# Layer 1's weights loaded early and from two queues, and tile 0's results added by VectorE

### Which function is being tuned?

```python
h = _layernorm(x) * (1 + ca) + sa
x = x + ga * _L0_attn_ref(h, WQ, WK, WV)              # banded softmax attention, width 64
h = _layernorm(x) * (1 + cb) + sb
x = x + gb * _L0_ffn_ref(h, Wr, br, W1, b1, W2, b2)   # top 2 of 16 experts: 128 -> 512 (relu) -> 128
...
h = _layernorm(x) * (1 + ca) + sa
x = x + ga * _L1_attn_ref(h, W_qkvb, W_o, ln_g, ln_b) # q, k, v, beta: 128 -> 3 x 1024 + 16; W_o: 1024 -> 128
h = _layernorm(x) * (1 + cb) + sb
x = x + gb * _L1_ffn_ref(...)                         # top 2 of 16 experts, and a shared expert (sw1, sw3, sw2)
```

### Which lines change?

`late` no longer holds `lnB`, which gets memory of its own. `load_layer1` is gone. Its small loads (14 DMAs, `lnB`'s two among them) are issued by SyncE directly behind the last `b2B` row, ahead of the zero rows. Its big ones are issued by ScalarE in layer 0's slots 6, 13, 20 and 27, behind the ReLU of the slot before: `Wqkvb` in three parts of 1024 columns (the last with 16 more), then `Wo`. Tile 0's two results are added by VectorE, not by GpSimd.

```diff
-        late = sb("late", [P, 4 * HD + NH + 2 * D])
+        late = sb("late", [P, 4 * HD + NH + 64])
+        lnB = sb("lnB", [P, 2, D])
-        lnB = late[:, 4 * HD + NH:4 * HD + NH + 2 * D].rearrange("p (k d) -> p k d", k=2)
...
-            def load_layer1():
-                sp.dma_start(Wqkvb[:, :], WqkvbT).then_inc(ld_l1, 16)
-                sp.dma_start(Wo[:, :, :], WoT.rearrange("(c p) d -> p c d", p=P)).then_inc(ld_l1, 16)
-                for k, w in enumerate((ln_g, ln_b)):
-                    sp.dma_start(lnB[:, k, :], all_row(w, D)).then_inc(ld_l1, 16)
...
+            for k, w in enumerate((ln_g, ln_b)):
+                sp.dma_start(lnB[:, k, :], all_row(w, D)).then_inc(ld_l1, 16)
+            for k, (w, b) in enumerate(((sw1, sb1), (sw3, sb3))):
+                sp.dma_start(sw13[:, k, :], w).then_inc(ld_l1, 16)
                 for c, (a, m) in enumerate(SC):
+                    sp.dma_start(sb13[0:m, k, c:c + 1], b[a:a + m].rearrange("(p a) -> p a", a=1)).then_inc(ld_l1, 16)
+            for c, (a, m) in enumerate(SC):
+                sp.dma_start(sw2s[0:m, c, :], sw2[a:a + m, :]).then_inc(ld_l1, 16)
+            a, m = SC[-1]
+            sp.dma_start(sw2s[m:m + 1, len(SC) - 1, :], sb2.rearrange("(a n) -> a n", a=1)).then_inc(ld_l1, 16)
...
-                    load_layer1()
...
             def add_results(t, b, q):
 
+                if t == 0:
+                    return
...
+            def attention_weights(t, b, q, e):
+
+                if t in (6, 13, 20):
+                    k = (6, 13, 20).index(t)
+                    c = slice(k * HD, (k + 1) * HD + NH * (k == 2))
+                    act.dma_start(Wqkvb[:, c], WqkvbT[:, c]).then_inc(ld_l1, 16)
+                elif t == 27:
+                    act.dma_start(Wo[:, :, :], WoT.rearrange("(c p) d -> p c d", p=P)).then_inc(ld_l1, 16)
...
-            run_slots(act, SLOTS, NX, [(0, tokens(0, router0["ss"])), (0, None), (1, relu)],
+            run_slots(act, SLOTS, NX, [(0, tokens(0, router0["ss"])), (0, None), (1, relu), (0, attention_weights)],
...
+            def first_results_added(t, k):
+
+                dve.wait_ge(d_g[0], 16)
+                after(dve, d_x, 2 * t + k)
+                dve.tensor_tensor(xt(t), xt(t), yg_first[:, 2 * D * t + k * D:2 * D * t + (k + 1) * D],
+                                  ALU.add).then_inc(d_x, 1)
...
+            first_results_added(0, 0)
+            first_results_added(0, 1)
             picks, places = pick_parts(dve, router1), place_parts(dve, router1)
             run_unrolled(NT, 4, [
```

More of the change, by code:

```diff
@@ L259, in build @@
         last_rows = SC[-1][1]
-        W0_LOADS, W1_LOADS, L1_LOADS = 16 * (2 + 4 + E), 16 * 7 * E, 16 * (4 + 2 * (1 + len(SC)) + len(SC) + 1)
+        W0_LOADS, W1_LOADS, L1_LOADS = 16 * (2 + 4 + E), 16 * 7 * E, 16 * (6 + 2 * (1 + len(SC)) + len(SC) + 1)
         s_consts = sem("constants_made")
@@ L650, in _ @@
                 sp.dma_start(b2B[:, e * D:(e + 1) * D], all_row(b2[e, :], D)).then_inc(ld_w0, 16)
-            def load_layer1():
-                sp.dma_start(Wqkvb[:, :], WqkvbT).then_inc(ld_l1, 16)
-                sp.dma_start(Wo[:, :, :], WoT.rearrange("(c p) d -> p c d", p=P)).then_inc(ld_l1, 16)
-                for k, w in enumerate((ln_g, ln_b)):
-                    sp.dma_start(lnB[:, k, :], all_row(w, D)).then_inc(ld_l1, 16)
[L657 to L660, removed]
-                for c, (a, m) in enumerate(SC):
-                    sp.dma_start(sw2s[0:m, c, :], sw2[a:a + m, :]).then_inc(ld_l1, 16)
-                a, m = SC[-1]
-                sp.dma_start(sw2s[m:m + 1, len(SC) - 1, :], sb2.rearrange("(a n) -> a n", a=1)).then_inc(ld_l1, 16)
+            for k, w in enumerate((ln_g, ln_b)):
+                sp.dma_start(lnB[:, k, :], all_row(w, D)).then_inc(ld_l1, 16)
+            for k, (w, b) in enumerate(((sw1, sb1), (sw3, sb3))):
+                sp.dma_start(sw13[:, k, :], w).then_inc(ld_l1, 16)
+                for c, (a, m) in enumerate(SC):
+                    sp.dma_start(sb13[0:m, k, c:c + 1], b[a:a + m].rearrange("(p a) -> p a", a=1)).then_inc(ld_l1, 16)
[3 more added lines that the diff above has]
+            sp.dma_start(sw2s[m:m + 1, len(SC) - 1, :], sb2.rearrange("(a n) -> a n", a=1)).then_inc(ld_l1, 16)
             for l in range(2):
@@ L1398, in layer1_constants @@
                     return
-                dve.wait_ge(ld_l1, 16 * (4 + 2 * (1 + len(SC)) + len(SC) + 1))
+                dve.wait_ge(ld_l1, L1_LOADS)
                 for k in range(2):
@@ L1842, in _ @@
             pe.wait_ge(e_yo, SLOTS)
-            pe.wait_ge(ld_l1, 16 * (4 + 2 * (1 + len(SC)) + len(SC) + 1))
+            pe.wait_ge(ld_l1, L1_LOADS)
             def bank7_read(hidden, betas, routed, picked, placed):
```

### What does the profiler show before the change?

One profiled execution on the slowest core, in us unless ns is written; L12 is line 12 of the kernel. 1 busy time (PEld: TensorE's weight loads), 2 busy tenths in 40 slices (PEclk: granted clock), 3 DMA queues, 4 the chain that ended last, 5 costly groups with the idle time before them and its releaser, 6 DMA issues.

```text
span 490.5 us, 11395 instructions
## 1 busy us (share of the span) xinstructions
PE 417.5 (85%) x2670; PEld 322.9 (66%) x2670; DVE 361.3 (74%) x1187; ACT 290.9 (59%) x753; POOL 255.2 (52%) x342
## 2 busy tenths in 40 slices
PE   3979953199999994679999999999897979999995
PEld 2667752199999993245566566656554568888885
DVE  5859985056666663698999999999966546777764
ACT  2447641045555551467887888888655237777771
POOL 4013757025454544244545676785667129766662
PEclk9999975589999997699999999999999998999998
DMA  8911225678777785422022041000001321322227
GB/s 233 283 23 51 69 64 114 114 202 227 201 201 201 207 251 164 101 73 64 3 68 57 20 111 34 11 24 12 12 23 44 100 65 37 88 81 80 64 78 205
DMA packets 60514, 49.79 MB, mean 102 GB/s; under 512 B 18092, under 2 KB 49901, under 8 KB 60322
## 3 DMA queue, kind: packets, MB, share of 16 engines
q1 hardware_dynamic: 53522, 39.07, 31.1%
q0 software_dynamic: 5056, 8.48, 5.2%
q10 hardware_dynamic: 1872, 1.52, 1.4%
HBM read 37.25 MB, written 13.73 MB: 104 GB/s over the span
## 4 chain that ended last, share of the span: by engine, by line
PE 53%; DVE 25%; issue 9%; POOL 4%; DMA 4%; ACT 3%; SPq 1%; DVEq 0%; ACTq 0%; POOLq 0%
PE bank L1811 9%; PE bank L1832 8%; PE bank L1866 5%; PE bank L1992 4%; PE bank L1803 3%; DVE qk_sums L1427 3%; PE bank L1925 3%; POOL sorted_tokens L845 3%; DVE sums L1450 3%; PE bank L1965 2%; PE bank L1820 2%; DVE big L1420 2%; DVE work L1464 2%; PE bank L1822 2%; PE bank L1824 2%
## 5 line engine op out<-in xcount | busy, mean ns | idle before, releaser
L860 POOL DMA_INDIRECT results<-work x94 | 92.7, 986 | 81.6 <-DVE work L1382 56.9
L1866 PE MATMUL bank<-late,work 128*128 128x512 f32 x192 | 92.9, 614 | 2.6 <-ACT work L1024 2.3
L1000 ACT ACTIVATE work<-bank,mcol 128x128 f32<-128x128 f32 x94 | 43.0, 457 | 46.8 <-PE bank L1803 46.7
L1866 PEld LDWEIGHTS bank<-late,work 128*128 128x128 f32 x192 | 33.8, 195 | 32.7 <-issue 29.3
L1811 PE MATMUL bank<-work,big 128*128 128x128 f32 x376 | 51.4, 281 | 0.0
L1832 PE MATMUL bank<-big,work 128*128 x376 | 50.3, 278 | 0.1
L1368 DVE TENSOR_SCALAR work<-bank,b_columns 128x128 f32<-128x128 f32 x94 | 28.6, 347 | 25.7 <-PE bank L1811 25.7
L1811 PEld LDWEIGHTS bank<-work,big 128*128 128x128 f32 x376 | 47.5, 198 | 0.0
L1832 PEld LDWEIGHTS bank<-big,work 128*128 128x128 f32 x376 | 46.5, 195 | 0.3 <-issue 0.3
L1009 ACT ACTIVATE work<-bank,b_columns 128x128 f32<-128x128 f32 x94 | 29.4, 363 | 27.3 <-PE bank L1811 27.3
L845 POOL DMA_INDIRECT sorted_tokens<-late,router_at x32 | 31.3, 978 | 20.0 <-issue 9.0
(11 more groups left out here) (263 smaller groups left out, 1090.1 us busy)
## 6 DMA issues: line engine op xcount, KB each, us to landing
big<-in_W SPq DMA_DIRECT2D x47, 256.0 KB, 3.3
work<-sorted_tokens SPq DMA_DIRECT2D x94, 65.0 KB, 2.2
big<-results SPq DMA_DIRECT2D x14, 256.0 KB, 3.0
big<-in_w SPq DMA_DIRECT2D x48, 56.0 KB
sorted_tokens<-zeros SPq DMA_DIRECT2D x26, 65.0 KB, 2.4
late<-in_WqkvbT SPq DMA_DIRECT2D x1, 1544.0 KB
big<-in_w SPq DMA_DIRECT2D x48, 32.0 KB
results<-work POOLq DMA_INDIRECT x94, 3.2
```

Of the source, the lines that this page charges most:

```text
L860: pool.indirect_dma_start(ys[l], bass.IndirectOffsetOnAxis(xg[b][:, D:D + 1].bitcast(I32), 0), yo[b], None, bounds_check=TOPK * T - 1, oob ...
L1000: act.activation(xgT[b % 2], bank[:, ends[b % 2], 0:P], ACT.Identity, bias=scale_shift[0], scale=scale_shift[1]).then_inc(e_xTc, 1)
L1866: last = pe.matmul(bank[:, 2 * k + i, :], h3T[b], Wqkvb[:, k * HD + i * 512:k * HD + (i + 1) * 512], start=True, stop=True)
```

### How long did it take before?

| | us |
|---|---|
| median of 3 runs | 494.35 |
| lowest, highest | 492.96, 494.37 |
| the profiled execution's own time | 492.24 |
| its span, first to last instruction | 490.5 |

### Faster or slower?

New time over old: 0.9858, so faster.

The change made the kernel faster: 487.38 us median of 4 runs (485.94 to 489.21) against 493.65 for the kernel before, a ratio of 0.9858 with a 95% interval of 0.9814 to 0.9903. That is 7.0 us less, between 4.8 and 9.2. The forecast was 494.0, with 492.4 to 496.6 as its range; the result lies outside.

A forecast was written before the change was run, and what follows sets the result against it. It took the handoff's chain of scatter, load and adds, and TensorE in the slots, as the path. Parts summed -0.35 + 0 + 0 + 0 from the 494.35 us median to 494.0, range 492.4 to 496.6.

The forecast's parts named there:

- part 2: Handoff to layer 1: big loads leave SyncE's end; nothing on the path waits for them, gain 0, at most 1.15 us.
- Part 1: Handoff to layer 1: VectorE instead of GpSimd adds tile 0's results, gain 0.35 us, bounds 0.05 and 0.44.
- Part 3: End of first attention: fourteen small loads ahead of the zero rows take 5.0 to 7.7 us of issue, cost 0.
- the 80.7 to 81.3 named as a sign: End of first attention: SyncE's first zero rows at 80.7 to 81.3 would show the forecast right.
- Part 4: Layer 0's expert slots: ScalarE issues four 512 KB loads in slots 6, 13, 20 and 27, cost 0.
- Both rivals that feared it: Expert slots: bursts delay expert loads, 498.4 us, chance 0.09; or a full queue holds ScalarE, 500.8 us, chance 0.02.
- The rival of sooner landings: Handoff: scatter and load land sooner with empty queues, up to 1.15 + 0.35 us gained, 492.85 us; chance 0.11.
- The sign named beside it: Handoff: scatter and load together not near 4.75 us would show the forecast wrong.

The follow-up runs named there:

- e3: The kernel before with only tile 0's adds moved to VectorE, all loads staying behind the slots: 494.7 us, ratio 0.9999.
- e6: The changed kernel with the 14 small loads back on SyncE behind slot 46, the big ones still ScalarE's: 488.12 us, ratio 0.9883.
- e8: The changed kernel plus 28 loads of 0.5 KB issued by SyncE behind the slots into a buffer nobody reads: 497.9 us, ratio 1.0022.
- e2: The changed kernel with tile 0's results added by GpSimd as before, so only the loads moved: 489.88 us, ratio 0.9908.
- e5: The changed kernel with the two big loads (2.06 MB) back on SyncE behind slot 46, the small ones still early: 487.98 us, ratio 0.9799.
- e4: The changed kernel with SyncE waiting for all 47 slots' scatters, not the 42 real ones, before loading the first results: 492.93 us, ratio 0.9988.
- e7: The kernel before with SyncE loading the first results ahead of layer 1's weights instead of behind them; GpSimd adds: 497.16 us, ratio 1.0049.
- e1: The changed kernel measured once more without any edit: 487.59 us, ratio 0.9867.

### Why was the prediction wrong, point by point?

- **The step that failed** is in part 2: "SyncE issued its last one at 188.93 + 0.34 = 189.27, 3.6 us before the landing that it waits for at 192.84. Cover gone: nothing." From this it took "Gain 0". SyncE waited for no landing there. It worked: some 0.9 us for a register load and what goes with it, then 16 waits already fulfilled, at 0.17 us from one to the next, 3.69 us in all, counted from the end of its last issue. The last landing that it really needed, a real slot's, had happened before; in the changed kernel the load goes out at 185.02. The chain of waits named the scatter that landed at 192.84, because that landing and the last of 16 fulfilled waits fell within 0.1 us of each other. In e3, e6 and e8 the same 3.5 to 3.7 us stand behind the last issue wherever that lies. The move was worth 3.94 us of handoff in the profiles and 4.5 us (3.1 to 6.0) in the time of e2, not 0.
- **What the prediction did not ask** was which slots `wait_real_results` asks for. The name and the register said that it is not all 47. The description of the kernel before has the same error: SyncE does not wait for the last scatter there, but for those of the real slots.
- **Part 1, the adds**: right by themselves (0.30 measured in e3 against 0.35, with instructions of 0.291 and 0.292 us), no change in the time in e3. In the changed kernel they are worth 2.20, since GpSimd, once the results are early, is the late one: it starts tile 0 only behind its last scatter. What is late next, once the wait for the results is gone, was not asked for GpSimd. In e3, where GpSimd stood idle beside them, the two adds ran without a hold, which agrees with the Trainium skill's rule in "SBUF — State Buffer", section "SBUF: two separate sides", by which such a hold takes a GpSimd instruction that reads SBUF meanwhile; a hold itself was not provoked in any run. In the changed kernel they are as short, though GpSimd scatters slot 45 from 189.14 to 190.12 beside the first. The row for the adds there:

```profile
L1423 DVE TENSOR_TENSOR xres<-xres,first_results x2: 284/288/292, 189.5 to 189.9; 128x128 f32<-128x128 f32 x2
```

- **Part 3, the small loads early**: right. The 14 took 6.60 us, within the 5.0 to 7.7 of the sum, and SyncE still waited 0.6 us for the counts behind them. The zero rows, at 81.39, were 0.1 us outside the 80.7 to 81.3 named as a sign, since the counts came later; the tokens landed at 92.86, before at 92.84.
- **Part 4, ScalarE's loads**: right. No idle time of TensorE before L1803's counterpart between 100 and 186, ScalarE's hold 0.34 to 0.39 us, and expert loads with medians to landing of 3.0 to 3.4 us by stretch, 3.3 over all as before. The copy of the tokens was not 0.2 us late either, as the sum had it. Both rivals that feared it fell, and with them the Trainium skill's rule on the 16 shared DMA engines as a danger here ("DMA: Bandwidth & Descriptors", section "Issuing engines are not separate DMA queues"). The rule itself agrees with e5: scatters issued by GpSimd land later beside SyncE's 2 MB.
- **The rival of sooner landings** had the right sign and the wrong place. The load of the first results takes as long as before (2.75, now 2.7 to 3.0); it is issued 8 us earlier. The sign named beside it, scatter and load near 4.75 us together, has no counterpart: the load no longer stands behind the last scatter.
- **From the handoff to the time**: the first statistics start 6.56 us earlier, 6.14 of it from the handoff and 0.42 because the slots end earlier in that execution. Of this the two profiles keep 5.4 at the end: 3.3 are lost and 2.1 won back with TensorE's clock, last section. The two measured gains, 7.0 and 6.6 us, agree with 6.1 to 6.6 within their intervals.
- **The range**: half of the spread below the sooner landings is 492.85 - 0.7 = 492.15, not 492.4. The result lies below both; no rival had a gain of more than 1.5 us.

### What carries over to other kernels?

An in-order queue that stands idle in the profile may be working through register loads and fulfilled waits; ask for its instructions before you call its time a wait, above all where the chain of waits ends on a landing within 0.1 us. In front of a transfer that many wait for, every earlier issue of its queue counts, however few its bytes (0.47 to 0.55 us each here, 0.51 for 0.5 KB; 3.10 for the one behind 2 MB), and so do the waits themselves. And ask what a wait is for: a loop padded to the worst case has a tail under which the next stage's loads can run, if the queue that issues them is free.

### What did the runs show of the hardware that was not expected?

TensorE's clock fell in one execution and not in another at the same work. The end of layer 1's attention in the kernel before (first two rows) and the changed kernel (last two), around a place where TensorE stands idle for 1.74 us until ScalarE is done (columns as above):

```profile
351.00:353.00 2.00, 0.45 (x5) 0.35 (x3) 1.86 (x7) 1.97 (x4) 0.42 (x2) 1.00 0.00 0
353.00:355.00 2.00, 1.81 (x16) 1.81 (x17) 1.97 (x2) 0.14 (x1) 1.49 (x1) 1.00 0.00 0
```

```profile
346.00:348.00 2.00, 1.41 (x12) 1.41 (x13) 1.97 (x2) 0.54 (x2) 1.09 (x1) 0.96 0.00 0
348.00:350.00 2.00, 2.00 (x9) 1.82 (x9) 2.00 (x10) 0.27 (x2) 1.27 (x1) 0.50 0.00 0
```

The idle time before is the same (in both, 1.74 us ended by ScalarE), the instructions are the same, and in the one TensorE goes on at 2.4 GHz, in the other at 1.2 GHz from 348 to past 350. There the 16 products of L1905 take 2.78 us; their counterparts of L1889 took 1.95. From the last start of the sums of q and k (L1427 in the kernel before, 353.5 there and 346.9 in the changed kernel) to that of the shared expert's last product (L1965 there, 400.2 and 396.9) the profiles show 46.7 us at a granted clock of 1.00 in the kernel before, in e4 and e7, and 49.5 to 50.1 at 0.93 in the changed kernel and in e1, e2, e3, e5, e6 and e8. From there to the end it is 88.1 to 88.2 us at 1.00 in the changed kernel, e1, e4, e6 and e7, and 89.2 to 90.3 at 0.95 to 0.98 in the kernel before, e2, e3, e5 and e8. So the changed kernel lost 3.3 us against the kernel before in the first stretch and won 2.1 back in the second.

What decides it isn't known; the idle time alone does not. Each kernel has one profile and only the changed kernel has two, which agree, so kernel and execution are not told apart. The executions of one kernel do differ, though, and time goes with the mean granted clock: beside e1 to e4 the kernel before took 490.12 us at 0.954 and 496.62 at 0.932. This goes with intervals as wide as 0.8%; no run was made to test it.
